# Queries and keys projected once per batch and brought into head order through scratch device memory

## The chip, the cores and the metric

One Trainium2 chip, 8 cores. Each core has two of the sixteen batches and all the weights; the cores exchange nothing. The metric is the device time of the slowest core in microseconds. The kernel before takes 202.64 us, the median of 3 runs (202.6 to 202.67).

## The reference

A transformer layer on x[16, 512, 128], in float32:

```python
q = (x @ Wq.T + bq).reshape(B, T, H, D)      # H = 16 heads, D = 8
k = (x @ Wk.T + bk).reshape(B, T, H, D)
v = (x @ Wv.T + bv).reshape(B, T, H, D)
scores = where(mask, -inf, einsum('bqhd,bkhd->bhqk', q, k) * attn_scale)
out = einsum('bhqk,bkhd->bqhd', softmax(scores), v) @ Wo.T + bo
x = layernorm(x + out)
# 8 experts, the two likeliest of each token, weighted:
x = layernorm(x + sum_e share_e(x) * (relu(x @ W1[e] + b1[e]) @ W2[e] + b2[e]))
```

## The kernel before

TensorE (PE) multiplies in two ways: plain float32, and the rounded type fp32r. So that scores keep their precision in fp32r, each number is split into a high part (the rounded value) and a low part (what the rounding left). A head has 8 numbers; in head order it fills 24 of 32 partitions: three copies of its 8 rows, of which one holds low parts, and two rows of ones (key side) for the maximum, which is subtracted through the same product. Four heads are a **group** (128 partitions), four groups a batch, eight groups a core.

**Projection before.** The weights `wqk` are laid out by the host in head order already, each head three times, so `project_qk` (L616, matmul L626) gives 128 partitions of one group at once, in two halves of 256 tokens. Queries and keys of 8 groups are 16 projections, 32 matmuls; a plain float32 matmul has two records in the trace, so that there are 64. ScalarE (ACT) rounds the result (`high_qk`, L860, L881), VectorE (DVE) or GpSimd (POOL) forms the difference (`stack_qk`, L1026 and L550), keys then go from `high` to their own tile `k_head` by 4 DMAs a group (`place_keys`, L472), queries into `q_base`. The first three groups are projected in the start-up, the others (`gg` 0 to 4 in `plan`) a matmul at a time in the slots of earlier groups.

**Attention.** A `slot` is a third of a head: 96 slots for 2 batches of 16 heads. In each slot PE issues, in this order, the scores of the slot (`score_unit`, L678), the scores for a maximum some 13 to 15 slots ahead (`max_unit`, L648), then what the table `plan` puts in the slot. ACT takes the exponential of the slot's scores (`exp_unit`, L910), then its stages of the plan; DVE the maxima (L1047); POOL the causal cuts (L541). Before a group's first score come `neg_max` (DVE, L1062 and L1063), `max_rows` (PE, L660 and L662) and `put_rows` (ACT, L900, writes `q_full`). The products with the values (`values`, L696) run one group behind. Each engine works strictly down its own list, and SyncE (SP) issues all DMAs down its list as well.

The eight banks of `ps` (PSUM): `ST` two for scores, `SM` two and `H` for maxima (`H` only in parts of the time), `PV` for the values' product, `Y` and `M` for the rest. A score unit waits for the exponential of two units before (`exp_done`).

**Expert weights.** SP issues `load_w2` (L452) after the start-up's `place_keys`, and then `load_w1` with the loads of `x_tok` and of the second batch's `xT` (L455 to L458). ACT splits w2 and w1 in eight pieces (`split_high`, L912, L916), the first in slot 8, behind that slot's exponential:

```python
    for i in range(W_PIECES):
        put(8 + 6 * i, "split_high", i)
        put(10 + 6 * i, "split_low", i)
    put(9, "residual_in", 0)
```

**Mix.** From slot 61 on the first batch's attention result is turned (`token_major`, `channels_T`), divided (`normalise`, DVE), projected (`project_out`, L738), added and normalised, then the experts of both batches follow until the end.

## Time and profile before

| | |
|---|---|
| median of 3 runs | 202.64 us |
| the profiled execution | 201.04 us, span of its slowest core 199.3 us |
| spans of the 8 cores | 187.3 to 199.3 us |
| busy, share of the span | PE 86%, DVE 72%, ACT 61%, POOL 43% |
| first score unit, last maximum | about 22.4 us, 104 us |

All rows are from the slowest core, core 5, in microseconds from the span's start. An engine's busy share is a mean over start-up (to 22 us), attention (22 to 120 us) and experts (120 to 199 us). PE's ends are modelled, so that "busy" is not the same as "at its peak". The clock column is the share of TensorE's full clock of 2.4 GHz that was granted: 0.50 is the level of 1.2 GHz.

### The profile page before, as it was taken

To read this page: it belongs to the slowest core of one execution; us is meant where nothing else is said; L and a number is where in the kernel's file an instruction comes from. 1 tells how busy PE (TensorE), PEld (TensorE's weight loads), DVE (VectorE), ACT (ScalarE), POOL (GpSimd) and SP (SyncE) were. 2 spreads that over 40 slices of the span, in tenths; PEclk is the share of its full clock that TensorE was granted. 3 is DMA by queue.
4 is the path that set the end of the run, shared out by engine and by line. 5 is a ranking of instruction groups with operands and counts; after the bars stand their busy time and mean duration, and the time that the engine had idled before them with its cause. 6 is when DMAs were issued, how large, how long until landed. Compare 5 with 4: busy or idle time off the path is not lost.

```text
span 199.3 us, 3350 instructions; the slowest of 8 cores (187.3 to 199.3 us)
## 1 busy us (share of the span) xinstructions
PE 172.0 (86%) x1051; PEld 116.3 (58%) x1051; DVE 142.8 (72%) x453; ACT 122.3 (61%) x233; POOL 86.3 (43%) x119
## 2 busy tenths in 40 slices
PE   4879975999999999999997999779679947999860
PEld 2758754667585766857544455537456833678630
DVE  3579799878789887788981040798987319799952
ACT  6296574868596785836656376635755609359711
POOL 8818036534566443231524122365705506358622
PEclk9999999999999999999997599999999995599996
DMA  4412797020200102000000004920000194001001
GB/s 81 133 26 66 168 273 235 2 54 3 53 0 18 39 0 56 0 3 0 2 0 5 0 0 90 264 74 0 0 0 0 38 206 186 0 0 54 0 3 54
DMA packets 6098, 10.89 MB, mean 55 GB/s; under 512 B 1008, under 2 KB 2288, under 8 KB 5824
## 3 DMA queue, kind: packets, MB, share of 16 engines
q1 hardware_dynamic: 6080, 10.67, 20.8%
q8 instruction: 9, 0.15, 0.3%
q14 instruction: 9, 0.07, 0.1%
HBM read 8.14 MB, written 0.56 MB: 44 GB/s over the span
## 4 chain that ended last, share of the span: by engine, by line
PE 55%; DVE 11%; issue 10%; DMA 7%; ACT 6%; POOL 5%; POOLq 1%; ACTq 0%; DVEq 0%
PE ps L678 12%; PE ps L696 11%; PE ps L648 9%; DMA sbc<-shares 6%; PE ps L626 6%; POOL k_head L592 4%; PE ps L782 4%; PE ps L797 3%; DVE ps L1047 3%; DVE hs L1162 2%; PE ps L662 2%; DMA shares<-scT 2%; PE ps L660 1%; ACT k_head L961 1%; PE ps L755 1%
## 5 line engine op out<-in xcount | busy, mean ns | idle before, releaser
L1047 DVE CUSTOM_DVE_ANT_0 ps<-ps,neg 128x512 f32<-128x512 f32 (+3 forms) x128 | 60.5, 512 | 13.4 <-PE ps L648 12.9
L910 ACT ACTIVATE probs<-ps 128x512 f32<-128x512 f32 (+1 forms) x96 | 49.0, 527 | 20.4 <-PE ps L678 20.1
L541 POOL TENSOR_SCALAR_AFFINE_SELECT probs<-probs 128x128 f32<-128x128 f32 x64 | 24.7, 406 | 63.3 <-ACT probs L910 63.3
L678 PE MATMUL ps<-q_full,k_head 128*128 128x512 f32 (+3 forms) x128 | 43.7, 386 | 1.1 <-ACT probs L910 0.6
L592 POOL TENSOR_TENSOR k_head<-hs,k_head 128x512 fp32r<-128x512 f32 x19 | 29.8, 1580 | 29.8 <-ACT k_head L961 29.7
L1162 DVE TENSOR_TENSOR hs<-hs,sbc 128x512 f32<-128x512 f32 x32 | 29.1, 943 | 17.1 <-DMA sbc<-shares 16.2
L648 PE MATMUL ps<-k_head,q_base 128*128 128x512 f32 (+3 forms) x128 | 37.1, 333 | 2.1 <-ACT k_head L991 1.2
L678 PEld LDWEIGHTS ps<-q_full,k_head 128*128 128x128 f32 x128 | 23.2, 194 | 19.9 <-ACT probs L910 10.2
L951 ACT ACTIVATE hs<-ps,packed 128x512 f32<-128x512 f32 x32 | 21.9, 686 | 10.5 <-PE ps L782 10.5
L797 PE MATMUL ps<-k_head,w2h 128*128 128x512 f32 x64 | 26.4, 422 | 2.0 <-DVE k_head L1155 1.0
L961 ACT ACTIVATE k_head<-hs 128x512 fp32r<-128x512 f32 x32 | 19.8, 626 | 13.0 <-DVE hs L1162 12.9
L696 PE MATMUL ps<-probs,v_aug 128*32 128x256 f32 (+2 forms) x384 | 27.3, 365 | 0.4 <-POOL probs L541 0.4
L648 PEld LDWEIGHTS ps<-k_head,q_base 128*128 128x128 f32 x128 | 21.9, 189 | 4.6 <-DVE q_base L1036 1.9
L626 PE MATMUL ps<-xT,wqk 128*128 128x256 f32 x64 | 21.1, 436 | 1.9 <-DMA xT<-xT_in 1.9
L1047 DVE DVE_READ_ACCUMULATOR2_ANT smax<- 128x1 f32 x128 | 18.0, 141 | 0.0
L797 PEld LDWEIGHTS ps<-k_head,w2h 128*128 128x128 f32 x64 | 12.5, 196 | 8.2 <-issue 3.5
L782 PE MATMUL ps<-y1h,w1h 128*128 128x512 f32 x32 | 14.0, 436 | 3.8 <-ACT hs L951 3.8
L626 PEld LDWEIGHTS ps<-xT,wqk 128*128 128x128 f32 x64 | 12.3, 215 | 4.1 <-DMA xT<-xT_in 2.7
L696 PEld LDWEIGHTS ps<-probs,v_aug 128*32 128x32 f32 x384 | 8.1, 109 | 10.9 <-issue 6.2
L782 PE MATMUL ps<-y1h,w1l 128*128 128x512 f32 x32 | 13.1, 410 | 0.0
L797 PE MATMUL ps<-k_head,w2l 128*128 128x512 f32 x32 | 13.1, 410 | 0.0
L782 PE MATMUL ps<-y1l,w1h 128*128 128x512 f32 x32 | 13.1, 409 | 0.0
(116 smaller groups left out, 218.5 us busy)
## 6 DMA issues: line engine op xcount, KB each, us to landing
sbc<-shares SPq DMA_DIRECT2D x16, 256.0 KB, 7.4
sbc<-w_in SPq DMA_DIRECT2D x2, 1024.0 KB, 9.3
k_head<-high SPq DMA_DIRECT2D x30, 64.0 KB, 2.0
wqk<-wqk_in SPq DMA_DIRECT2D x4, 128.0 KB, 4.6
xT<-xT_in SPq DMA_DIRECT2D x2, 256.0 KB, 6.0
x_tok<-x_tok_in SPq DMA_DIRECT2D x2, 256.0 KB, 9.6
out<-o_tok SPq DMA_DIRECT2D x4, 128.0 KB, 1.9
packed<-packed_in SPq DMA_DIRECT2D x1, 146.0 KB, 4.8
```

The costliest lines, as they stand in the source:

```text
L541: G.affine_select(out=v, in_=v, compare_op=ALU.is_ge, fill=0.0, base=0, pattern=pattern, channel_multiplier=-1).then_inc(causal, 1)
L592: G.tensor_tensor(hs_l[:, U % HB, :], hs[:, U % SB, :], hs_h[:, U % HB, :].bitcast(F32), ALU.subtract).then_inc(hs_l_done, 1)
L626: mm = nc.tensor.matmul(qk_bank(n)[1][:, at], wqk[:, g, w, :], xT[:, b, at], start=True, stop=True)
L648: mm = nc.tensor.matmul(max_bank(n)[1][:, at:at + P * (i + 1)], q_base[:, (NG * b + g) % 3, P * i:P * i + P], k_head[:, h, 0:P * (i + 1)], ...
L678: mm = nc.tensor.matmul(ST[n % 2][:, at:at + T - P * i], k_head[:, GH * g + j, P * i:P * i + P], q_full[:, (NG * b + g) % 2, P * i:T], sta ...
L696: mm = nc.tensor.matmul(PV[32 * j:32 * j + 32, q:end], v_aug[:, i, head_of(g, j), :], probs[:, n % 2, j, at:at + end - q], start=(piece == ...
L782: mm = nc.tensor.matmul(hidden_bank(U)[1], w[:, at:at + P], y[:, b, :], start=(k == 0), stop=(k == 2))
L797: mm = nc.tensor.matmul(y_bank(b)[1], w[:, C * u:C * u + C], h[:, U % HB, :], start=False, stop=(k == 2 and u == HU - 1))
L910: A(probs[:, gg % 2, j, at:at + width], ST[n % 2][:, 0:width], ACT.Exp).then_inc(exp_done, 1)
L951: A(hs[:, U % SB, :], hidden_bank(U)[1], ACT.Relu, bias=b1).then_inc(relu_done, 1)
L1047: ins = V.tensor_tensor_reduce(scores, scores, neg[:, T - P * (i + 1):T], 1.0, MASKED, ALU.add, ALU.max, smax[:, GH * g + j, i:i + 1])
L1162: V.tensor_tensor(hs[:, U % SB, :], hs[:, U % SB, :], sbc[:, u // 2, :], ALU.mult).then_inc(hs_done, 1)
```

## The change

- Only groups 0 and 1 of the first batch are still projected in head order (`STACKED_GROUPS` = 2). For the whole of a batch there is now `project_own`: queries and keys each in one projection of 128 channels (2 matmuls of 256 tokens each, weights `own`, packed by POOL from `wqk` in the start-up; bias `own_bias`, by 8 small DMAs of 32 numbers). The first batch's stand in the start-up where the third group's stood, the second's in slots 13 and 16.
- `split_own`: ACT writes the sum with bias twice (`base`, `own_high`), POOL the difference (`own_low`).
- `write_stack`: 3 DMAs for keys and 3 for queries write the parts (256 KB each) to the scratch tensor `stacks` in device memory. `read_stack`: for each group 4 DMAs for the keys and 4 for the queries (48 KB each) bring heads back, 24 partitions each, into `k_head` and `q_base`. `place_ones` puts the rows of ones by 4 DMAs.
- `Y` is now the third score bank (a score unit waits for the exponential of three units before), `H` the third bank of maxima throughout; what used `Y` in the first batch's mix uses `M` (`mix_bank`), and `token_major` and `project_out` move by up to two slots.
- DVE's `stack_qk` and ACT's `high_qk` of the later groups go.

```diff
--- before.py
+++ after.py
-    return 2 <= n < 2 * STARTUP_GROUPS
+    return n >= 2
...
@@ -80,11 +79,10 @@
 BEFORE_END = (89, 92, 94, 95, 95)
 LAG = 13
 ROWS_BEFORE = 2
-STARTUP_GROUPS = 3
+STACKED_GROUPS = 2
 PLACED_ON_SCALAR = (0, 1)
 W_PIECES = 8
 ZERO_STEPS = (2, 1, 1, GH)
-PROJECTED_FIRST = 6
 WARM_UPS = 4
@@ -111,20 +109,17 @@
         put(first + UNITS * GH - 1 - (AHEAD if gg else AHEAD_FIRST), "neg_max", gg)
         put(first - (ROWS_BEFORE if gg else 1), "max_rows", gg)
         put(first - (ROWS_BEFORE if gg else 1), "put_rows", gg)
-        n = gg + STARTUP_GROUPS
-        if n < B * NG:
-            for part, slots in ((0, (first, first + 1) if gg else (-1, -1)), (1, (first + 8, first + 11))):
-                for half in range(2):
-                    put(slots[half], "project_qk", 2 * n + part, half)
-                put(max(slots[1], 1), "high_qk", 2 * n + part)
-                put(max(slots[1], 1) + 2, "stack_qk", 2 * n + part)
-                if part == 0:
-                    put(max(slots[1], 1) + 2, "place_keys", n)
+        if gg >= NG:
+            put(max(first - UNITS * HEADS + UNITS * GH + 1, 18), "read_stack", gg)
         if gg:
             put_values(first + 2, gg - 1)
             if g % 2 == 0:
                 put(first + 8, "copy_pv", *divmod((gg - 1) // 2, 2))
+    for w, slot in ((1, 13), (0, 16)):
+        for half in range(2):
+            put(slot, "project_own", 1, w, half)
+        put(slot, "split_own", 1, w)
+        put(slot + 1, "write_stack", 1, w)
     put(-2, "project_v", 0)
     put(-1, "place_v", 0, 0)
     put(3, "place_v", 0, 1)
@@ -144,8 +139,8 @@
         for slot, stage in slots:
             put(slot, *stage[:1], b, *stage[1:])
-    mix(0, ((61, ("token_major", 0)), (61, ("token_major", 1)), (62, ("normalise", 0)), (63, ("normalise", 1)),
-            (65, ("channels_T",)), (66, ("copy_oT",)), (69, ("project_out",)), (69, ("first_norm",)),
+    mix(0, ((61, ("token_major", 0)), (63, ("token_major", 1)), (62, ("normalise", 0)), (64, ("normalise", 1)),
+            (65, ("channels_T",)), (66, ("copy_oT",)), (67, ("project_out",)), (68, ("first_norm",)),
             (70, ("first_stats", 0)), (72, ("first_stats", 1)), (74, ("first_deviation",)),
             (82, ("first_scaled", 0)), (77, ("first_scaled", 1)), (83, ("rows_T",)),
             (83, ("copy_rows",)), (82, ("split_rows",)), (86, ("logits",)), (85, ("copy_logits",)),
...
-        base = [probs[:, 1, n, 0:T] for n in range(2)]
+        base = [hs[:, n, :] for n in range(4)]
+        own_high, own_low = y1h, y1l
         hs_h, hs_l = k_head[:, 0:HB, :], k_head[:, HB:2 * HB, :]
         KEYS, QUERIES = (0, 1), 2
         ps = ctx.enter_context(nc.psum_tensor("ps", [P, 8, T], F32))
-        ST = [ps[:, 0, :], ps[:, 1, :]]
+        ST = [ps[:, n, :] for n in range(2)]
         SM = [ps[:, 2, :], ps[:, 3, :]]
         PV, H, Y, M = (ps[:, n, :] for n in range(4, 8))
...
-            if n < TWO_FROM:
-                return (("SM0", SM[0]), ("SM1", SM[1]), ("H", H))[n % 3]
-            if n < THREE_FROM:
-                return (("SM0", SM[0]), ("SM1", SM[1]))[n % 2]
-            return (("SM0", SM[0]), ("SM1", SM[1]), ("H", H))[(n - THREE_FROM) % 3]
+            return (("SM0", SM[0]), ("SM1", SM[1]), ("H", H))[n % 3]
+        def score_bank(n):
+            return (Y, ST[0], ST[1])[n % 3]
         def hidden_bank(U):
...
         def tiles(bank):
             return bank.rearrange("p (n c) -> p n c", n=NT)
         def v_bank(b):
-            return (("PV", PV), ("Y", Y))[b]
+            return (("PV", PV), ("M", M))[b]
...
-            if n < 2 * STARTUP_GROUPS:
-                return (("Y", Y), ("H", H), ("ST0", ST[0]), ("ST1", ST[1]), ("PV", PV), ("M", M))[n]
-            return (("Y", Y), ("H", H))[n % 2]
+            return (("Y", Y), ("H", H), ("ST0", ST[0]), ("ST1", ST[1]))[n]
+        def own_bank(b, w):
+            return ("PV", PV) if b == 0 and w else ("M", M)
+        def own_order(b, w):
...
         shares = nc.dram_tensor("shares", (B, E, T), F32, kind="Internal").ap()
...
             sp.dma_start(wvo[:, :, :], wvo_in).then_inc(wvo_loaded, 16)
+            rows = packed_in.rearrange("(j r) c -> j r c", r=ROWS)[:, 0:D, :]
+            for g in range(NG):
+                for w, column in ((0, BQ), (1, BK)):
+                    sp.dma_start(own_bias[GH * D * g:GH * D * (g + 1), w:w + 1],
+                                 rows[:, :, column + g:column + g + 1],
+                                 allow_slow_non_contiguous=True).then_inc(own_bias_loaded, 16)
...
+            def place_ones():
+                for g in range(STACKED_GROUPS, NG):
+                    sp.wait_ge(keys_zeroed[g], ZERO_STEPS[g])
+                for j in range(GH):
+                    at = ROWS * j + SPLIT * D
+                    heads = k_head.rearrange("p (g h) t -> p g h t", h=GH)[at:at + 2, STACKED_GROUPS:NG, j, :]
+                    sp.dma_start(heads.bitcast(F32), high[at:at + 2, KEYS[0], :].bitcast(F32).unsqueeze(1).broadcast_to(
+                        [2, NG - STACKED_GROUPS, T])).then_inc(ones_in, 16)
+            def write_stack(b, w):
+                for s in range(SPLIT):
+                    part, ready = ((own_high, own_high_done), (own_low, own_low_done))[int(s == 2 - w)]
+                    sp.wait_ge(ready, own_order(b, w))
+                    sp.dma_start(stacks[b, w, :, s], part[:, w, :].bitcast(F32)).then_inc(stack_out[2 * b + w], 16)
+            def read_stack(n):
+                b, g = divmod(n, NG)
+                if n == STACKED_GROUPS:
+                    sp.wait_ge(ones_in, 16 * GH)
+                sp.wait_ge(stack_out[2 * b + 1], 16 * SPLIT)
+                if b:
+                    sp.wait_ge(st_done, UNITS * (HEADS * (b - 1) + GH * (g + 1)))
+                for j in range(GH):
+                    sp.dma_start(k_head[ROWS * j:ROWS * j + SPLIT * D, GH * g + j, :].bitcast(F32),
+                                 stacks[b, 1, GH * g + j].rearrange("s d t -> (s d) t")).then_inc(keys_in[GH * g + j], 16)
+                sp.wait_ge(stack_out[2 * b], 16 * SPLIT)
+                if n < 3:
+                    sp.wait_ge(stack_zeroed, 1)
+                else:
+                    sp.wait_ge(sm_done, UNITS * GH * (n - 2))
+                    sp.wait_ge(mr_done, n - 2)
+                for j in range(GH):
+                    sp.dma_start(q_base[ROWS * j:ROWS * j + SPLIT * D, n % 3, :].bitcast(F32),
+                                 stacks[b, 0, GH * g + j].rearrange("s d t -> (s d) t")).then_inc(queries_in[g], 16)
             def spread(b):
                 sp.wait_ge(scT_copied, b + 1)
...
-            for g in range(STARTUP_GROUPS):
+            for g in range(STACKED_GROUPS):
                 place_keys(g)
-            stages = {"load_w2": load_w2, "load_w1": load_w1, "place_keys": place_keys, "spread": spread, "store": store}
+            place_ones()
+            for w in (1, 0):
+                write_stack(0, w)
+            for n in range(STACKED_GROUPS, NG):
+                read_stack(n)
+            stages = {"load_w2": load_w2, "load_w1": load_w1, "write_stack": write_stack, "read_stack": read_stack,
+                      "spread": spread, "store": store}
             for slot in range(SLOT_FIRST, SLOT_END):
                 run(stages, slot)
...
             G.memset(k_head[:, GH:2 * GH, :].bitcast(F32), 0.0).then_inc(keys_zeroed[1], 1)
+            for g in range(NG):
+                pool.wait_ge(wqk_loaded[g], 16)
+            pool.wait_ge(wq_scaled_done, NG)
+            for w in range(2):
+                G.tensor_copy(own[:, w, :].rearrange("p (g j d) -> p g j d", g=NG, d=D),
+                              wqk.rearrange("p g w (j r) -> p g w j r", r=ROWS)[:, :, w, :, 0:D]).then_inc(own_copied, 1)
+            pool.wait_ge(packed_loaded, 16)
+            pool.wait_ge(own_bias_loaded, 16 * 2 * NG)
+            G.tensor_tensor(own_bias[:, 0:1], own_bias[:, 0:1], packed[:, SCALE:SCALE + 1], ALU.mult).then_inc(own_bias_set, 1)
+            G.memset(q_base[:, 2, :].bitcast(F32), 0.0).then_inc(stack_zeroed, 1)
             G.memset(lgT[:, :], 0.0).then_inc(lgT_set, 1)
             def causal_head(n):
@@ -549,6 +626,16 @@
                 low = high[:, KEYS[gg % len(KEYS)] if w else QUERIES, :]
                 G.tensor_tensor(low if w else q_base[:, gg % 3, :], base[n % 2], low.bitcast(F32),
                                 ALU.subtract).then_inc(stack_pool_done, 1)
+            def split_own(b, w):
+                pool.wait_ge(own_base_done, own_order(b, w))
+                pool.wait_ge(own_high_done, own_order(b, w))
+                if b:
+                    pool.wait_ge(stack_out[w], 16 * SPLIT)
+                G.tensor_tensor(own_low[:, w, :], base[2 + w], own_high[:, w, :].bitcast(F32),
+                                ALU.subtract).then_inc(own_low_done, 1)
             def residual_in(b):
...
+            def project_own(b, w, half):
+                pe.wait_ge(xT_loaded[b], 16)
+                pe.wait_ge(own_copied, 2)
+                if half == 0:
+                    take(own_bank(b, w)[0], (own_high_done, own_order(b, w)))
+                at = slice(half * T // 2, (half + 1) * T // 2)
+                mm = nc.tensor.matmul(own_bank(b, w)[1][:, at], own[:, w, :], xT[:, b, at], start=True, stop=True)
+                if half == 1:
+                    mm.then_inc(own_done, 1)
             def project_v(b):
...
+                    if NG * b + g < STACKED_GROUPS:
+                        pe.wait_ge(*stacked(2 * g + 1))
+                    else:
+                        pe.wait_ge(queries_in[g], 16 * GH * (b + (g >= STACKED_GROUPS)))
                 if u == 0:
                     pe.wait_ge(keys_in[h], 16 * (b + 1))
...
                 if j == 0 and u == 0:
                     pe.wait_ge(rows_put, NG * b + g + 1)
-                if n >= 2:
-                    pe.wait_ge(exp_done, n - 1)
+                if n >= 3:
+                    pe.wait_ge(exp_done, n - 2)
                 for i, at in KEY_UNITS[u]:
-                    mm = nc.tensor.matmul(ST[n % 2][:, at:at + T - P * i], k_head[:, GH * g + j, P * i:P * i + P],
+                    mm = nc.tensor.matmul(score_bank(n)[:, at:at + T - P * i], k_head[:, GH * g + j, P * i:P * i + P],
                                           q_full[:, (NG * b + g) % 2, P * i:T], start=True, stop=True, skip_group_check=True)
                 mm.then_inc(st_done, 1)
...
                 pe.wait_ge(scT_copied, b + 1)
+                if b == 0:
+                    pe.wait_ge(exp_done, SLOT_ATTEND - 2)
                 nc.tensor.matmul(y_bank(b)[1], ident_r[:, :], y1h[:, b, :], start=True, stop=False)
                 nc.tensor.matmul(y_bank(b)[1], ident_r[:, :], y1l[:, b, :], start=False, stop=False)
...
-                    if n - 2 >= 2:
-                        act.wait_ge(*stacked(n - 2))
                     A(base[n % 2], qk_bank(n)[1], ACT.Identity, bias=bias[:, w, g:g + 1]).then_inc(base_done, 1)
                 A(high[:, buffer, :], qk_bank(n)[1], ACT.Identity, bias=bias_lo[:, w, g:g + 1],
                   scale=packed[:, LO_Q + w:LO_Q + w + 1]).then_inc(high_done, 1)
+            def split_own(b, w):
+                act.wait_ge(own_bias_set, 1)
+                act.wait_ge(own_done, own_order(b, w))
+                if b:
+                    act.wait_ge(stack_out[w], 16 * SPLIT)
+                A(base[2 + w], own_bank(b, w)[1], ACT.Identity, bias=own_bias[:, w:w + 1]).then_inc(own_base_done, 1)
+                A(own_high[:, w, :], own_bank(b, w)[1], ACT.Identity, bias=own_bias[:, w:w + 1]).then_inc(own_high_done, 1)
```

SP's list in the start-up, from the load of `wvo` to the loads that follow the start-up (`sbc<-w_in` is first w2, then w1; `high`, `y1h` and `y1l` hold parts of keys and queries). Before:

```order
L449 DMA wvo<-wvo_in 128x256
L472 DMA k_head<-high 32x512 [waits keys_zeroed0,stack_done]
L472 DMA k_head<-high 32x512
L472 DMA k_head<-high 32x512 [waits keys_zeroed1,stack_pool_done]
L472 DMA k_head<-high 32x512 x3
L472 DMA k_head<-high 32x512 [waits keys_zeroed2,stack_pool_done]
L472 DMA k_head<-high 32x512 x3
L452 DMA sbc<-w_in 128x2048
L455 DMA x_tok<-x_tok_in 128x512
L456 DMA xT<-xT_in 128x512
```

With the change, from behind the keys of group 1:

```order
L503 DMA k_head<-high 2x2x512 x3
L511 DMA stacks<-y1h 16x8x512 [waits own_high_done]
L511 DMA stacks<-y1l 16x8x512 [waits own_low_done]
L511 DMA stacks<-y1h 16x8x512 [waits own_high_done] x3
L511 DMA stacks<-y1l 16x8x512 [waits own_low_done]
L523 DMA k_head<-stacks 24x512 [waits stack_out1,ones_in]
L523 DMA k_head<-stacks 24x512 x3
L533 DMA q_base<-stacks 24x512 [waits stack_zeroed,stack_out0]
L533 DMA q_base<-stacks 24x512 x3
L523 DMA k_head<-stacks 24x512 [waits stack_out1]
L523 DMA k_head<-stacks 24x512 x3
L533 DMA q_base<-stacks 24x512 [waits mr_done,sm_done,stack_out0]
```

The load of w2 stood behind the ten `place_keys` DMAs of the start-up; it now stands behind six of them, the 4 of ones, 6 writes to `stacks` and 16 reads from it.

ACT's list around the first piece of w2 (L910 and L1016 are exponentials), before:

```order
L910 ACTIVATE probs<-ps 128x512 [waits st_done] x2
L910 ACTIVATE probs<-ps 128x256 [waits st_done]
L916 ACTIVATE w2h<-sbc 128x512 [waits w2_loaded]
L910 ACTIVATE probs<-ps 128x512 [waits st_done] x2
L900 ACTIVATE q_full<-ps 128x512 [waits mr_done]
L910 ACTIVATE probs<-ps 128x256 [waits st_done]
L881 ACTIVATE high<-ps,bias_lo,packed 128x512 [waits stack_pool_done,qk_done]
```

and with the change:

```order
L1016 ACTIVATE probs<-ps 128x512 [waits st_done] x2
L1016 ACTIVATE probs<-ps 128x256 [waits st_done]
L1022 ACTIVATE w2h<-sbc 128x512 [waits w2_loaded]
L1016 ACTIVATE probs<-ps 128x512 [waits st_done] x2
L1006 ACTIVATE q_full<-ps 128x512 [waits mr_done]
L1016 ACTIVATE probs<-ps 128x256 [waits st_done]
```

The piece of w2 kept its place: nine exponentials of group 0 ahead of it, the last three and `q_full` of group 1 behind it.

## Rows read from the trace of the kernel before

**Rows 1.** The page: busy time by engine; the chain that ended last, by line.

```profile
PE 172.0 (86%) x1051; PEld 116.3 (58%) x1051; DVE 142.8 (72%) x453; ACT 122.3 (61%) x233; POOL 86.3 (43%) x119
...
PE ps L678 12%; PE ps L696 11%; PE ps L648 9%; DMA sbc<-shares 6%; PE ps L626 6%; POOL k_head L592 4%; PE ps L782 4%; PE ps L797 3%; DVE ps L1047 3%; DVE hs L1162 2%; PE ps L662 2%; DMA shares<-scT 2%; PE ps L660 1%; ACT k_head L961 1%; PE ps L755 1%
```

**Rows 2.** Windows: start:end, us, busy PE, PEld, DVE, ACT, POOL; clock, DMA share, GB/s.

```profile
45.20:57.04 11.84, 11.84 (x96) 7.75 (x95) 9.73 (x39) 8.76 (x19) 5.35 (x11) 1.00 0.10 24
57.04:68.88 11.84, 11.84 (x95) 7.74 (x95) 9.72 (x39) 9.13 (x19) 7.13 (x12) 1.00 0.10 24
```

**Rows 3.** The chain that ended last, projections of one group: start, us, what.

```profile
45.90 0.43 PE ps L626 x2
...
47.02 0.43 PE ps L626 x2
...
47.97 0.48 PE ps L626 x2
48.69 0.57 PE ps L696 x8
...
55.31 0.43 PE ps L626 x2
```

**Rows 4.** Timeline, the turn from one group to the next: start, us, engine, line.

```profile
45.64 0.60 ACT L900 ACTIVATE q_full<-ps 128x512 fp32r<-128x512 f32 x1 [0.36 <-PE ps L662]
...
46.29 0.50 PE L678 MATMUL ps<-q_full,k_head 128*128 128x512 f32 x1
```

**Rows 5.** Timeline of the start-up, POOL and SP's queue.

```profile
14.19 1.28 POOL L550 TENSOR_TENSOR high<-probs,high 128x512 fp32r<-128x512 f32 x1 [4.83 <-ACT high L881]
...
18.28 1.29 POOL L550 TENSOR_TENSOR q_base<-probs,high 128x512 fp32r<-128x512 f32 x1
...
20.75 0.57 SPq L452 DMA_DIRECT2D sbc<-w_in  x1
```

**Rows 6.** SP's issues by tile: count, then min/median/max ns of one.

```profile
L472 SPq DMA_DIRECT2D k_head<-high x30: 507/575/656, 11.4 to 76.9; - x30
...
L487 SPq DMA_DIRECT2D sbc<-shares x16: 320/430/910, 120.6 to 160.9; - x16
L478 SPq DMA_DIRECT2D shares<-scT x2: 289/324/359, 119.0 to 155.6; - x2
```

**Rows 7.** DMAs issued 20.00 to 21.30 us: KB each, us to landing; chain: a store in device memory.

```profile
sbc<-w_in SPq DMA_DIRECT2D x1, 1024.0 KB, 7.2
...
119.02 1.55 DMA shares<-scT
```

**Rows 8.** Windows with heavy DMA or an idle PE, columns as in rows 2.

```profile
160.00:163.00 3.00, 1.95 (x9) 1.24 (x7) 0.00 (x0) 0.00 (x0) 0.00 (x0) 1.00 0.99 223
163.00:165.70 2.70, 0.00 (x0) 0.00 (x0) 1.90 (x3) 1.22 (x3) 0.51 (x1) 0.89 1.00 276
165.70:175.00 9.30, 9.26 (x20) 5.88 (x21) 8.19 (x12) 5.66 (x11) 4.38 (x3) 0.50 0.13 50
...
30.20:32.90 2.70, 0.69 (x6) 0.49 (x4) 2.63 (x5) 1.05 (x2) 2.59 (x3) 1.00 0.90 312
...
107.00:113.50 6.50, 6.12 (x31) 2.65 (x29) 0.69 (x1) 2.90 (x6) 1.24 (x3) 0.51 0.01 4
```

**Rows 9.** Timeline of slots 8 to 12, ACT and the first score of group 1.

```profile
28.43 1.06 ACT L910 ACTIVATE probs<-ps 128x512 f32<-128x512 f32 x2 [0.99 <-PE ps L678]
29.39 0.62 ACT L916 ACTIVATE w2h<-sbc 128x512 fp32r<-128x512 f32 x1
...
34.47 0.50 PE L678 MATMUL ps<-q_full,k_head 128*128 128x512 f32 x1
```

**Rows 10.** The chain: maxima and values; the same values piece at the lower clock.

```profile
31.65 1.20 DVE nmax L1063
...
108.87 1.01 PE ps L696 x8
```

**Rows 11.** Waits from 33.40 to 81.57 us: us in total, times, longest.

```profile
PEld ps L678 <- ACT probs L910: 4.1, 12, 0.4
```

More of the change, by code:

```diff
@@ L71 @@
 UNIT_AT = ((0, T), (T, T), (2 * T, 2 * P))
-TWO_FROM, THREE_FROM = 21, 78
 AHEAD = 15
@@ L668, in score_unit @@
                 if n == 0:
-                    for m in range(2, 4):
+                    for m in (0, 2, 3):
                         pe.wait_ge(*stacked(m))
@@ L683, in values @@
                 n = NG * b + g
-                if n == 0 and piece == 0:
-                    pe.wait_ge(*stacked(4))
                 if piece == 0:
@@ L836, in _ @@
                     max_unit(n)
-                if slot - SLOT_FIRST < len(startup) - PROJECTED_FIRST:
-                    project_qk(*startup[PROJECTED_FIRST + slot - SLOT_FIRST])
+                later = slot - SLOT_FIRST
+                if later < 2:
+                    project_qk(2 * STACKED_GROUPS - 1, later)
+                elif later < 6:
+                    project_own(0, int(later < 4), later % 2)
                 elif slot < 0:
@@ L984, in _ @@
                       "copy_y": copy_y, "second_scaled": second_scaled}
-            for n in range(2 * STARTUP_GROUPS):
+            for n in range(2 * STACKED_GROUPS):
                 if n == 2:
```

94 lines of the change are left out of this document (50 added, 44 removed).

## The prediction

> **What bounds the kernel now.** I read the page first: PE is the busiest engine, and the chain that ended last is mostly its scores, values and maxima, with 6% in the projections L626 [rows 1]. The windows say where: two groups of attention in a row take 11.84 us each, PE is busy for all of it, DVE for 9.73 and 9.72, ACT for 8.76 and 9.13, at full clock (2.4 GHz) [rows 2]. So between about 33 and 95 us PE's own work sets the pace. The chain then shows the projections' price there, and the timelines of the start-up show SP's queue, which the change lengthens most. The question for each part is what ends last where it lies.
>
> **Projections that go.** A group's four projection matmuls stand in the chain at 0.43, 0.43, 0.48 and 0.43 us [rows 3]. Of the 40 records behind the start-up, 20 matmuls, two lay ahead of the first score and one in slot 8, where PE waits for other things soon after; I count them at nothing. Of the other 17, five stand in the last slot of a group, right ahead of the first score of the next. That score waits for q_full, which ACT has ready at 46.24 us; it starts at 46.29, and the projection at 45.90 (0.43 us) only filled the time [rows 3, 4]. The cover gone, the wait shows in its place: worth nothing. Twelve are left: 12 x 0.44 = 5.3 us less. The second batch's `project_own` is four matmuls of the same shape, 4 x 0.44 = 1.8 us more. **Sum -3.5 us**; -5.7 if all 17 count.
>
> In the start-up the numbers agree: twelve matmuls before, eight and four now, in the same places. ACT's pairs and POOL's differences there are of the old kinds. POOL's packing of `own`, the bias and one memset fall in its idle 4.83 us ahead of 14.19 [rows 5]: 0, up to +1 us if the eight small bias loads are late. DVE and ACT lose their later `stack_qk` and `high_qk`; both had room beside PE [rows 2], so that is worth 0.
>
> **SP's queue, and w2.** This is the large term. The load of w2 was issued at 20.75 us and landed 7.2 us later, at 27.95 [rows 5, 7]; ACT's first piece of it ran at 29.39 us without waiting for it [rows 9]. Now ahead of it:
> - the keys of group 1 can go when POOL's first difference ends, 14.19 + 1.28 = 15.5 us [rows 5]; four at 0.575 us [rows 6] end at 17.8, the four DMAs of ones, of the same kind, at 20.1;
> - six writes of 256 KB. The last parts are ready at 18.28 + 1.29 = 19.6 us [rows 5], so nothing holds them but SP; at 0.43 us each, the issue of a load of that size [rows 6], the last is out at 22.7. They move 1.57 MB. The trace shows 223 to 312 GB/s in loaded stretches [rows 8]: 5.0 to 7.1 us, behind the 1.55 us of a small store [rows 7]: all landed at 26.7 to 28.8 us. I take 27.7;
> - the four key reads of group 2 go out meanwhile, but its query reads wait for the queries' writes. Twelve reads remain behind 27.7 us. At 0.43 us (load from device memory) they end at 32.9; at 0.575 and the slower writes at 35.7, at 0.32 and the faster writes at 30.5 [rows 6].
>
> The last four reads also wait for `max_rows` of group 0, done by 22 us: covered. So w2 is issued at **32.9 us instead of 20.75** and lands 7.2 us later, **at 40.1** (37.7 to 42.9).
>
> The Trainium skill ("DMA: Bandwidth & Descriptors", "Anatomy of one DMA") fits a DMA as about 2.0 us plus the bytes over 436 GB/s. As an estimate by it the writes would be done at 20.1 + 2.0 + 3.6 = 25.7 us and w2 would land at 38.1, for a total 2.0 us less than mine. The stretches above stay under that rate, so I keep my own figure.
>
> ACT reaches the first piece of w2 in slot 8, near 29.4 us as before, and now stands there for 10.7 us. Behind it on ACT are the exponentials of slots 9 to 11 and q_full of group 1. PE can issue three more score units into three banks and then has nothing: score 12 needs q_full. When w2 has landed ACT needs 0.62 for the piece, 1.06 for two exponentials [rows 9] and 0.60 for q_full [rows 4], 2.3 us: score 12 starts at 42.4 us, where it started at 34.47 [rows 9]. **+7.9 us** (+5.5 to +10.7). The stall hides a gain as well: before, PE stood 2.0 us of 2.7 there [rows 8] for the maxima's negation on DVE, which took 1.20 us [rows 10] while POOL worked on the residual. Group 2's reads (keys and queries by about 32 us) are due in slot 9 or 10 and fall into the stall; xT of the second batch, some 7 to 8 us behind its issue at 34, is due in slot 13 near 43: just in time.
>
> **The clock.** PE is then idle for some 8 to 9 us. The trace shows what follows an idle PE: after a stretch of 2.7 us without a matmul the granted clock is 0.50 (1.2 GHz) for the next 9.3 us, with PE busy 9.26; another stretch, 107 to 113.5 us, has 0.51 [rows 8]. A values piece took 1.01 us there against 0.57 [rows 3, 10], 44% of the time lost. 6.5 x 0.44 = 2.9 us, a little less because ACT and POOL have arrears of their own to work off: **+2.7 us** (0 to +4.1, from 9.3 x 0.44).
>
> **Banks.** The first batch's mix now shares M: the second half of `token_major` waits for the first half's `normalise`, and `channels_T` stands one slot behind the other half's `normalise` instead of two. These are DVE steps behind a maximum in DVE's list. I put **+0.6 us** (0 to +2, one slot of each kind). The third score bank meets little here: in 48 us PE's weight loads waited 4.1 us for exponentials while PE itself was busy [rows 2, 11]. 0. The later reads of the second batch are issued ten slots and more ahead of their use: 0.
>
> **Sum.** 7.9 + 2.7 - 3.5 + 0.6 = **+7.7 us**. Against the profiled execution's 201.04 us that is 208.7; that execution was 1.6 us below the median, and 202.64 + 7.7 = **210.3 us**.
>
> **The rivals.**
> 1. *w2 comes in time, faster than before.* If w2 landed by 30.1 us, ACT would not stand, and score 12 would start 2.1 us earlier than before, since POOL's residual (x_tok comes behind w2) no longer meets DVE's negation and PE's 2.0 us go [rows 8, 10]. That gives 202.64 - 2.1 - 3.5 + 0.6 = 197.6 us. It turns on one thing: w2 issued by 22.9 us, i.e. writes and reads together some 10 us quicker than by the rows; or slot 8 reached later. For it: no row shows a 256 KB store. Against: twelve issues alone are 3.8 us at their quickest [rows 6]. Chance 0.12.
> 2. *Near the old time.* w2 lands at about 35 us, under my bound: score 12 at 37.3, +2.8, a shorter idle with a clock cost of 0.7. 202.64 + 2.8 + 0.7 - 3.5 + 0.6 = 203.2 us. Chance 0.13.
> 3. *The third bank pays.* If the 4.1 us of waits in four groups [rows 11] are real for PE, eight groups give back up to 8 us: 210.3 - 8 = 202.3 us. Against: PE is busy 11.84 of 11.84 us, and after values pieces its weight loads cannot come sooner anyway. Chance 0.09.
> 4. *The reads are late as well,* or the bias loads hold up POOL: above 215 us, chance 0.03.
>
> **Numbers.** The forecast has 0.63; its own bounds are 205 to 215 us. The range of **203 to 215** takes in rival 2 and leaves out rival 1, most of rival 3 and rival 4. What a measurement can tell from no change is 0.2%, 0.4 us. Faster: rival 1, half of rival 3, a little of rival 2: 0.18. The same 0.05. Slower 0.77.
>
> **What would show it.** ACT waiting some 10 us for the DMA of w2 ahead of its first w2 piece, with PE idle beside it and a granted clock of 0.50 after it; w2 issued near 33 us; a middle group of 10.5 us instead of 11.84; 32 records fewer of projections. I am wrong if w2 is issued before 28 us, if ACT's piece of w2 starts without a wait, if the clock stays at 1.00 behind the stall, or if a group stays near 11.8 us.

## The result and the profile after

The changed kernel takes **209.12 us** (median of four runs, 208.21 to 210.4) where the kernel before took 202.62 beside it (202.6 to 202.67). The ratio is 1.0306, with a 95% interval of 1.0242 to 1.0369: slower by 3.1%, 6.5 us. Some executions of any of these kernels are slower, with a lower granted clock on the cores of one die; ratios, intervals and means of spans below are over the others, medians and ranges over all. The profiled execution took 208.21 us, with a span of 206.5 on its slowest core, core 7; the profiled one of before took 201.04 us.

The page of the changed kernel: busy times; the granted clock in 40 slices of 5.16 us; the chain that ended last, by engine. They answer to [rows 1].

```profile
PE 168.5 (82%) x1019; PEld 113.6 (55%) x1019; DVE 136.1 (66%) x443; ACT 117.8 (57%) x227; POOL 87.7 (42%) x125
...
PEclk9999995558999999999979999999987998599998
...
PE 39%; DVE 13%; issue 12%; DMA 11%; ACT 8%; SPq 7%; POOL 3%; POOLq 1%; ACTq 0%; DVEq 0%
```

PE has 32 records fewer and is busy for 3.5 us less, and yet the span is longer. SP's own queue now holds 7% of the chain. The three 5s in the clock lie at 31 to 46 us, so that is where to look.

SP's queue in the changed kernel, on the timeline (start, us, engine, line, tiles, count):

```profile
21.41 0.59 SPq L511 DMA_DIRECT2D stacks<-y1l  x1
22.05 1.93 SPq L511 DMA_DIRECT2D stacks<-y1h  x3
24.03 0.79 SPq L511 DMA_DIRECT2D stacks<-y1l  x1
25.41 1.99 SPq L523 DMA_DIRECT2D k_head<-stacks  x4
27.84 2.55 SPq L533 DMA_DIRECT2D q_base<-stacks  x4
30.44 1.80 SPq L523 DMA_DIRECT2D k_head<-stacks  x4
32.35 1.74 SPq L533 DMA_DIRECT2D q_base<-stacks  x4
34.13 0.41 SPq L477 DMA_DIRECT2D sbc<-w_in  x1
```

The chain over the same stretch (start, us, what):

```profile
24.03 3.80 DMA stacks<-y1l
...
34.13 5.99 DMA sbc<-w_in
...
40.14 0.63 ACT w2h L1022
```

Read them together. The last write of a stack leaves SP at 24.8 and lands at 27.83; the query reads wait for it. Twelve reads later, w2 is issued, at 34.13 us where it was 20.75 [rows 5], and it lands 6.0 us after that. Of the 16.3 us from the end of group 1's keys, at 17.86, to w2, SP stood still for only 1.0 (24.82 to 25.41 and 27.40 to 27.84); its 26 issues of ones, writes and reads take the other 15.2.

Who waits for w2: the waits from 0 to 60 us (us in total, times, longest), then the timelines of ACT and of PE.

```profile
ACT w2h L1022 <- DMA sbc<-w_in: 11.8, 1, 11.8
...
PE ps L781 <- ACT q_full L1006: 8.0, 3, 6.8
...
PE ps L751 <- DMA q_base<-stacks: 3.7, 1, 3.7
```

```profile
40.14 0.63 ACT L1022 ACTIVATE w2h<-sbc 128x512 fp32r<-128x512 f32 x1 [11.85 <-DMA sbc<-w_in]
40.67 1.07 ACT L1016 ACTIVATE probs<-ps 128x512 f32<-128x512 f32 x2
41.63 0.60 ACT L1006 ACTIVATE q_full<-ps 128x512 fp32r<-128x512 f32 x1
```

```profile
31.88 0.80 PE L751 MATMUL ps<-k_head,q_base 128*128 128x512 f32 x1 [3.66 <-DMA q_base<-stacks]
...
42.28 0.80 PE L781 MATMUL ps<-q_full,k_head 128*128 128x512 f32 x1 [6.82 <-ACT q_full L1006]
```

ACT's program comes to the first piece of w2 and stands there for 11.85 us. The operation that PE needs, q_full, stands behind that piece and two exponentials on the same engine. So PE shows a wait for ACT, and ACT's own wait shows the DMA behind it. PE had already stood 3.66 us for the queries. Score 12 starts at 42.28 us; before it was 34.47 [rows 9].

Windows of the changed kernel, columns as in [rows 2]: the stall, group 1, two middle groups, group 5, group 6.

```profile
32.00:40.14 8.14, 3.46 (x12) 2.97 (x12) 2.12 (x8) 0.00 (x1) 0.00 (x0) 0.50 0.73 239
42.41:57.74 15.33, 14.50 (x94) 9.51 (x94) 8.68 (x33) 9.58 (x20) 8.65 (x13) 0.82 0.51 148
57.74:68.72 10.98, 10.32 (x86) 6.38 (x86) 8.46 (x35) 7.78 (x17) 5.91 (x11) 1.00 0.21 60
68.72:79.68 10.96, 10.30 (x86) 6.37 (x86) 8.46 (x35) 7.40 (x16) 6.78 (x11) 1.00 0.14 38
...
91.58:105.69 14.11, 12.41 (x105) 8.45 (x105) 10.24 (x41) 7.04 (x15) 3.08 (x8) 1.00 0.00 0
105.69:118.20 12.51, 11.20 (x81) 6.71 (x81) 8.76 (x38) 7.11 (x15) 5.27 (x11) 0.86 0.01 2
```

The clock is at its lower level (0.50, 1.2 GHz) in the stall and for the first 5 us behind it, which makes 0.82 as the mean of group 1, and that group takes 15.33 us. The middle groups take 10.97 where they took 11.84 [rows 2], and PE is no longer busy for all of it: 0.66 us of each is idle.

To see the whole, I took from the trace of each of the eight cores when q_full of each group is ready, and averaged. (A group runs from one such moment to the next; the table is worked out from the timelines of ACT.)

| stretch, mean of 8 cores, us | before | after | difference |
|---|---|---|---|
| start to q_full of group 1 (slots 0 to 11) | 35.02 | 42.08 | +7.06 |
| group 1 | 12.00 | 15.09 | +3.09 |
| groups 2 and 3 | 11.84, 11.83 | 10.98, 10.97 | -1.72 |
| group 4 | 12.70 | 11.92 | -0.78 |
| groups 5 and 6 | 12.62, 11.12 | 14.11, 11.73 | +2.10 |
| group 7's q_full to the end | 87.41 | 85.03 | -2.38 |
| span | 194.55 | 201.91 | +7.36 |

Group 6 needs a look core by core: it takes 10.97 or 10.98 us on four cores and 12.47 to 12.49 on cores 2, 3, 5 and 7, where the clock from 106 to 109 us is 0.50 to 0.61. In the kernel before it takes 11.11 to 11.13 on all eight.

### The profile page after: what moved, and what is told of

Read it like the earlier page. It is cut to its first block, busy times and chain, and to the rows that moved or that the text cites. A ratio compares the mean times of both kernels' runs of the same rounds, so it can differ in the third digit from the quotient of the medians.

```text
span 206.5 us, 3294 instructions; the slowest of 8 cores (198.0 to 206.5 us)
## 1 busy us (share of the span) xinstructions
PE 168.5 (82%) x1019; PEld 113.6 (55%) x1019; DVE 136.1 (66%) x443; ACT 117.8 (57%) x227; POOL 87.7 (42%) x125
## 4 chain that ended last, share of the span: by engine, by line
PE 39%; DVE 13%; issue 12%; DMA 11%; ACT 8%; SPq 7%; POOL 3%; POOLq 1%; ACTq 0%; DVEq 0%
PE ps L781 10%; PE ps L796 9%; PE ps L751 6%; DVE hs L1265 5%; DMA sbc<-shares 5%; PE ps L880 3%; DMA sbc<-w_in 3%; PE ps L898 2%; DVE k_head L1258 2%; SPq L533 2%; ACT q_full L1006 2%; DMA stacks<-y1l 2%; POOL k_head L679 2%; DVE ps L1150 1%; DMA shares<-scT 1%
## 5 line engine op out<-in xcount | busy, mean ns | idle before, releaser
L1016 ACT ACTIVATE probs<-ps 128x512 f32<-128x512 f32 (+1 forms) x96 | 48.2, 526 | 23.3 <-PE ps L781 23.0
L781 PE MATMUL ps<-q_full,k_head 128*128 128x512 f32 (+3 forms) x128 | 41.3, 373 | 9.6 <-ACT q_full L1006 9.6
L751 PE MATMUL ps<-k_head,q_base 128*128 128x512 f32 (+3 forms) x128 | 39.2, 350 | 5.7 <-DMA q_base<-stacks 3.7
L679 POOL TENSOR_TENSOR k_head<-hs,k_head 128x512 fp32r<-128x512 f32 x19 | 27.8, 1472 | 30.8 <-ACT k_head L1067 29.5
L781 PEld LDWEIGHTS ps<-q_full,k_head 128*128 128x128 f32 x128 | 24.3, 200 | 25.6 <-ACT q_full L1006 10.1
L1265 DVE TENSOR_TENSOR hs<-hs,sbc 128x512 f32<-128x512 f32 x32 | 28.6, 926 | 14.4 <-DMA sbc<-shares 14.2
L751 PEld LDWEIGHTS ps<-k_head,q_base 128*128 128x128 f32 x128 | 23.5, 202 | 8.7 <-DMA q_base<-stacks 4.0
L1067 ACT ACTIVATE k_head<-hs 128x512 fp32r<-128x512 f32 x32 | 19.8, 626 | 12.0 <-DVE hs L1265 11.8
L1258 DVE TENSOR_TENSOR k_head<-hs,k_head 128x512 fp32r<-128x512 f32 x13 | 12.0, 921 | 0.1
L880 PEld LDWEIGHTS ps<-y1h,w1h 128*128 128x128 f32 x32 | 6.3, 197 | 5.5 <-ACT hs L1057 3.8
```

The source lines that it names most:

```text
L679: G.tensor_tensor(hs_l[:, U % HB, :], hs[:, U % SB, :], hs_h[:, U % HB, :].bitcast(F32), ALU.subtract).then_inc(hs_l_done, 1)
L751: mm = nc.tensor.matmul(max_bank(n)[1][:, at:at + P * (i + 1)], q_base[:, (NG * b + g) % 3, P * i:P * i + P], k_head[:, h, 0:P * (i + 1)], ...
L781: mm = nc.tensor.matmul(score_bank(n)[:, at:at + T - P * i], k_head[:, GH * g + j, P * i:P * i + P], q_full[:, (NG * b + g) % 2, P * i:T], ...
L880: mm = nc.tensor.matmul(hidden_bank(U)[1], w[:, at:at + P], y[:, b, :], start=(k == 0), stop=(k == 2))
L1016: A(probs[:, gg % 2, j, at:at + width], score_bank(n)[:, 0:width], ACT.Exp).then_inc(exp_done, 1)
L1067: A(hs_h[:, U % HB, :], hs[:, U % SB, :], ACT.Identity).then_inc(hs_h_done, 1)
```

## The experiments

All the kernels below compute the whole reference. Each ran beside the kernel before on the same chip; each ratio is to that. Since the slowest core of a run varies, I also give the mean of the eight cores' spans against that of before in the same job. The changed kernel, 202.0 us by this mean, has only one execution of before beside it (+7.4); against the 195.0 to 196.2 of before in the three jobs below it is +5.8 to +7.0. I take +6.2, and so a difference of less than about 1 us from it can't be told from none.

### Is it w2's place in the queue?

**before_late_w2.** The kernel before, with the load of w2 held back. As SP works down its list, the loads behind it are late as well: x_tok, xT, w1 and the later keys. Up to 60 us PE waits for none of these.

```diff
             def load_w2():
+                sp.wait_ge(sm_done, 25)
                 sp.dma_start(w2, w2_in).then_inc(w2_loaded, 16)
```

> The kernel before with nothing changed but that SP waits for the 25th maximum unit before it issues w2, and so all loads behind it: w2 issued near 31 us instead of 20.75 and landed near 38 to 39. Theory A: ACT stands about 9 us in slot 8, score 12 starts near 41 instead of 34.5, the clock falls: +6.5 and +3, so 211 to 213 us. Rival B (a late w2 is harmless): 203 us.

Measured: 207.58 us (206.01 to 209.87), ratio 1.0339 (1.0212 to 1.0467), mean of cores +4.3. So late loads, without any of the change, cost most of what the change does, though less than the 9.5 us that I expected. The waits from 0 to 60 us, and the window of group 1:

```profile
ACT w2h L917 <- DMA sbc<-w_in: 7.9, 1, 7.9
```

```profile
42.43:55.87 13.44, 13.44 (x96) 9.00 (x94) 9.90 (x37) 8.86 (x18) 6.67 (x11) 0.89 0.33 107
```

ACT waited 7.9 us and not 11.8, and the low clock ended sooner: group 1 took 13.4, not 15.3. In this kernel PE had no wait for queries ahead of the stall.

**late_split.** The changed kernel, with the use of w2 moved behind group 1's q_full.

```diff
-        put(8 + 6 * i, "split_high", i)
-        put(10 + 6 * i, "split_low", i)
-    put(9, "residual_in", 0)
+        put(20 + 6 * i, "split_high", i)
+        put(22 + 6 * i, "split_low", i)
+    put(21, "residual_in", 0)
```

> The changed kernel with only the use of w2 and x_tok moved: the eight pieces of w (ACT and POOL) and the first residual each 12 slots later, loads where they were. Theory A (ACT's wait for w2 in slot 8 stopped attention): the 11.9 us wait of ACT goes, but xT of the second batch, which lands near 42 us behind w2, is due in slot 13 near 34 us, so PE then waits for it some 5 to 7 us. Net 1 to 3 us below the changed kernel: 206 to 208 us. Rival B (the wait for w2 is harmless, since the reads or PE's own work set the end): no change, 209 us. Rival C (w2 was all there was): the whole 8 us and the clock's 3 come back, 198 us.

Measured: 208.29 us (205.76 to 208.54), ratio 1.0287 (1.0177 to 1.0398), mean of cores +5.7. The wait for w2 is gone and score 12 starts at 35.59 us, and still nothing came back that can be told. The timeline of PE shows why:

```profile
35.59 0.79 PE L781 MATMUL ps<-q_full,k_head 128*128 128x512 f32 x1 [0.15 <-ACT q_full L1006]
...
42.60 2.08 PE L726 MATMUL ps<-xT,own 128*128 128x256 f32 x4 [4.84 <-DMA xT<-xT_in]
```

The second batch's xT, which `project_own` needs, stands two places behind w2 in the same queue. The stall in front had hidden it. I had called it "just in time"; that holds only while PE stands still.

**late_split_early_xT.** The same, and xT of the second batch loaded right after wvo.

```diff
             sp.dma_start(wvo[:, :, :], wvo_in).then_inc(wvo_loaded, 16)
+            sp.dma_start(xT[:, 1, :], xT_in[1]).then_inc(xT_loaded[1], 16)
```

> As late_split, and xT of the second batch loaded in the start-up right behind wvo. Theory A: nothing waits behind the big loads any more; what is left of the stall is PE's wait for group 2's queries, about 3.7 us near 28 to 32 us. Against the changed kernel 6 to 8 us of shift and 3 us of clock come back: 198 to 200 us, faster than before by 1 to 2%. Rival B: no change, 209 us. Rival D (the changed mix and the turns of groups cost more than the projections gave): about 203 us.

Measured: 200.81 us (199.85 to 201.57), mean of cores -2.0; no interval. With both late loads out of PE's way the slowdown is gone, some 8 us of it by the means. (The first residual, on POOL, moved with them, which has an effect of its own: see "Together".) What is left is the queries' wait, 2.3 us on PE, with a low clock behind it. Windows of its core 4:

```profile
34.75:38.00 3.25, 3.25 (x9) 2.88 (x10) 2.00 (x8) 1.41 (x3) 0.77 (x2) 0.50 0.89 292
38.00:42.00 4.00, 4.00 (x25) 2.01 (x25) 1.25 (x4) 2.15 (x5) 1.77 (x3) 0.70 1.04 333
42.00:50.02 8.02, 7.36 (x62) 4.74 (x61) 5.63 (x23) 5.75 (x12) 4.70 (x8) 1.00 0.79 258
```

**ones_early.** The changed kernel, with the four small DMAs of ones issued while SP waits for the second group's keys anyway.

```diff
-            for g in range(STACKED_GROUPS):
-                place_keys(g)
+            place_keys(0)
             place_ones()
+            place_keys(1)
```

> The changed kernel with the four DMAs of ones moved on SP's list from behind group 1's keys to ahead of them, where SP stood from 12.6 to 15.5 us. Nothing else. Theory A (SP's list up to w2 is the path of the stall): writes, reads and w2 come 2.8 us earlier, ACT waits 9.1 us instead of 11.9, and the whole is 2 to 3 us below the changed kernel, 206 to 207 us. Rival B (DMA bandwidth, not SP's list, sets when w2 lands): less than 1 us.

Measured: 207.48 us, ratio 1.0285 (1.0215 to 1.0354), mean of cores +5.2. SP's queue in it:

```profile
12.71 2.78 SPq L503 DMA_DIRECT2D k_head<-high  x4
...
32.11 0.41 SPq L477 DMA_DIRECT2D sbc<-w_in  x1
```

The ones take 2.78 us of SP, as in the changed kernel, but in a gap. w2 leaves 2.0 us sooner and ACT's wait falls from 11.8 to 8.9. By the means over the cores (+5.2) about 1 us of it reaches the end, where I had expected 2 to 3; the intervals of the two ratios overlap, so it is not shown that any of it does.

### What does the low clock cost?

**stall_kept_warm.** In the stall of the changed kernel PE runs matmuls whose results nobody reads.

```diff
+                if slot in (9, 11):
+                    pe.wait_ge(v_placed, 2)
+                    for n in range({9: 14, 11: 30}[slot]):
+                        keep_warm(PV)
```

> The changed kernel with 44 idle matmuls of 512 columns on the bank PV, 14 behind slot 9 and 30 behind slot 11, where PE stands. Theory A's clock term: the first group after the stall took 15.3 us at a granted clock of 0.50 for its first 5 us; with PE kept busy the clock stays at 1.00 and that group takes about 12.3 us, 3 us less in all: 206 us. Rival E (the group is long since ACT and POOL catch up, not through the clock): clock 1.00 but the time stays within 0.7 us of 209.

Measured: 208.42 us, ratio 1.0315 (1.02 to 1.0431), mean of cores +6.5. The idle matmuls outlasted the stall: score 12 started at 44.70 instead of 42.28. Group 1 was then quicker by as much:

```profile
44.70:57.45 12.75, 11.92 (x95) 7.78 (x93) 8.56 (x33) 9.28 (x19) 6.94 (x10) 1.00 0.49 142
```

**kept_warm_shorter.** The same with 14 and 18 of them.

> stall_kept_warm with 18 idle matmuls instead of 30 behind slot 11: the 30 ran on to 44.7 us, 2.3 us past q_full, and so hid the gain they brought (the group behind them took 12.8 us instead of 15.4). If that reading is right, score 12 starts near 42.5 us at a clock of 1.00, the group takes about 12.8 us and the whole is 2 to 3 us below the changed kernel: 206 to 207 us. If the clock is not what costs there: 209 us as before.

Measured: 207.89 us, ratio 1.0297 (1.0212 to 1.0382), mean of cores +5.2. Score 12 starts at 42.85, and the window is

```profile
42.85:55.65 12.80, 11.97 (x95) 7.83 (x93) 8.61 (x34) 9.32 (x19) 8.13 (x13) 1.00 0.58 167
```

The same group with the same work takes 15.33 us at a clock of 0.82 and 12.80 at 1.00: the low clock costs 2.5 us there (13.28 against 15.09 as the mean of eight cores, 1.8). Of the whole it gave back about 1 us by the means of the spans, where I had expected 2 to 3, and by the ratios nothing that can be told.

### What is a projection worth?

**before_double_later_proj.** The kernel before, with each projection record behind the start-up issued twice: four more pairs of L627 in a group, where the change takes four away.

```diff
-                mm = nc.tensor.matmul(qk_bank(n)[1][:, at], wqk[:, g, w, :], xT[:, b, at], start=True, stop=True)
+                for again in range(1 + (n >= 2 * STARTUP_GROUPS)):
+                    mm = nc.tensor.matmul(qk_bank(n)[1][:, at], wqk[:, g, w, :], xT[:, b, at], start=True, stop=True)
```

> The kernel before with each of the 20 later projection matmuls issued twice with the same result. If PE's own work sets the pace (the prediction), 18 of them lie behind the first score and each costs its 0.44 us: +7 to +8 us, 210 us. Rival (PE's busy time is only modelled and it is paced by DVE or ACT): under 4 us more, 206 us or less.

Measured: 210.13 us, ratio 1.0388 (1.0297 to 1.0479), mean of cores +7.1. Two middle groups:

```profile
51.85:65.13 13.28, 13.28 (x103) 9.34 (x102) 9.88 (x38) 9.33 (x19) 5.62 (x10) 1.00 0.09 20
65.13:78.42 13.29, 13.29 (x103) 9.35 (x102) 9.90 (x38) 8.97 (x18) 6.84 (x11) 1.00 0.09 22
```

Four pairs add 13.28 - 11.84 = 1.44 us, 0.36 each, and PE stays busy for all of it. Taking four away gave only 0.87, and 0.15 of that is the third bank's (next section). What is missing is seen at the turn from one group to the next in the changed kernel:

```profile
78.10 0.50 PE L763 MATMUL ps<-q_base,ident_r 128*128 128x512 f32 x1 [0.26 <-DVE nmax L1166]
...
79.68 0.50 PE L781 MATMUL ps<-q_full,k_head 128*128 128x512 f32 x1 [0.40 <-ACT q_full L1006]
```

Pairs that are gone had filled PE's time while DVE negated the maxima and ACT copied q_full; now PE waits for both, 0.66 us in a group.

### What do the banks cost and bring?

**after_two_score_banks.** The changed kernel with scores in two banks, as before.

```diff
         def score_bank(n):
-            return (Y, ST[0], ST[1])[n % 3]
+            return ST[n % 2]
...
-                if n >= 3:
+                if n >= 2:
-                    pe.wait_ge(exp_done, n - 2)
+                    pe.wait_ge(exp_done, n - 1)
```

> The changed kernel with the two score banks of before (a score unit waits for the exponential of two units before); Y is then unused in attention, the mix stays on M. If the third bank pays nothing (the prediction): 209 us, within 0.5. Rival (the third bank hides the exponential): 2 to 5 us more, 211 to 214 us, and groups of 11.5 us instead of 11.0.

Measured: 209.04 us, ratio 1.0322 (1.028 to 1.0364), mean of cores +6.6. The third bank can't be seen in the time. In the groups it can, just: as the mean of eight cores a middle group takes 11.13 us with two banks and 10.98 with three.

**after_two_banks_mix_on_Y.** From that, the first batch's mix, with its slots, and the second batch's values go to Y as before, which the scores no longer need.

```diff
         def turn_bank(b, half):
-            return (M, ST[1] if b == B - 1 else M)[half]
+            return (M, ST[1] if b == B - 1 else Y)[half]
...
         def y_bank(b):
-            return (("M", M), ("ST0", ST[0]))[b]
+            return (("Y", Y), ("ST0", ST[0]))[b]
...
         def v_bank(b):
-            return (("PV", PV), ("M", M))[b]
+            return (("PV", PV), ("Y", Y))[b]
```

> As after_two_score_banks, and the first batch's mix and the second's values back on Y, in the slots of before. The prediction put 0.6 us on the mix through M; the trace of the changed kernel shows PE waiting 0.9 us ahead of max_rows of group 6 for the sum on DVE that frees M, and a group of 14.1 us where the kernel before took 12.6. If M is the cause, this is 1 to 2 us faster than after_two_score_banks; if not, the same within 0.4 us.

Measured: 206.54 us, ratio 1.0198 (1.0142 to 1.0255), mean of cores +3.9; its interval and that of **after_two_score_banks** do not meet. Group 5, which holds the mix, takes 12.62 us instead of 14.12 and group 4, which holds the second batch's values, 11.54 instead of 12.07 (means of eight cores): 2.0 us. In group 5 of the changed kernel PE waits for DVE's steps that free M, on its timeline:

```profile
98.15 0.63 PE L826 MATMUL ps<-ident,o_tok 128*128 128x128 f32 x4 [0.37 <-DVE o_tok L1181]
...
104.14 0.47 PE L763 MATMUL ps<-q_base,ident_r 128*128 128x512 f32 x1 [0.93 <-DVE x_tok L1187]
```

The second row is not in the mix at all: it is the maxima's transpose of the next group, which needs M as well.

### Together

**late_early_mix_on_Y** joins the late use of w2, the early xT and the mix on Y.

> late_split_early_xT and after_two_banks_mix_on_Y together. If both effects are real and add: 1 to 2 us below late_split_early_xT, 197 to 199 us. If the mix is harmless: as late_split_early_xT.

Measured: 199.47 us (198.71 to 201.91), mean of cores -3.0; no interval. The queries still came 2.4 us late.

**all_fixes_ones_early** adds the earlier ones.

> late_early_mix_on_Y with the ones moved as in ones_early. There PE still waited about 2.4 us for group 2's queries and then ran group 1 in 15.3 us at a granted clock that had fallen to 0.50. With the queries 2.8 us earlier that wait should all but vanish, and the clock with it: group 1 in about 12.5 us. 2 to 4 us below late_early_mix_on_Y: 195.5 to 197.5 us, faster than before by 2.5 to 3.5%. If the clock falls all the same: 198 to 199 us.

Measured: **196.28 us** (195.39 to 197.43), ratio **0.9758** (0.9698 to 0.9818), mean of cores -4.5. This version beats both kernels. Its SP queue and its windows:

```profile
31.96 0.36 SPq L478 DMA_DIRECT2D sbc<-w_in  x1
```

```profile
22.00:46.00 24.00, 21.74 (x143) 15.06 (x142) 18.50 (x78) 16.60 (x35) 10.12 (x18) 1.00 0.75 248
32.76:45.46 12.70, 12.20 (x94) 7.83 (x94) 8.59 (x35) 9.10 (x19) 7.25 (x12) 1.00 0.95 330
```

w2 is as late as in **ones_early**, and nobody minds: PE is busy for 21.74 of the 24.00 us from 22 to 46, the clock stays at 1.00, and group 1 takes 12.70 us. q_full of group 1 is ready 2.3 us sooner than in the kernel before (32.73 against 35.02, means of eight cores).

Most of that last gain is not the change's but comes with the later residual. The negation of group 1's maxima on DVE, on the timelines of the kernel before and of this one:

```profile
30.30 1.32 DVE L1062 TENSOR_SCALAR nmax<-smax 128x16 fp32r<-128x16 f32 x1
30.30 1.27 POOL L556 TENSOR_TENSOR x_tok<-x_tok,bo 128x512 f32<-128x512 f32 x1
31.65 1.19 DVE L1063 SCALAR_TENSOR_TENSOR nmax<-smax,nmax 128x16 fp32r<-128x16 f32 x1
```

```profile
30.71 0.18 DVE L1167 TENSOR_SCALAR nmax<-smax 128x16 fp32r<-128x16 f32 x1
30.93 0.19 DVE L1168 SCALAR_TENSOR_TENSOR nmax<-smax,nmax 128x16 fp32r<-128x16 f32 x1
```

The two DVE operations take 2.5 us beside POOL's residual and w2's low part (1.3 to 2.5 on the eight cores, 2.0 as a mean), and 0.4 us on all eight where those come twelve slots later. That is 1.6 of the 4.4 us between the mean spans of the two profiled executions (194.55 and 190.16). The kernel before could move its residual and w2's pieces in the same way; no run here has it do so. So how much of the 2.4% belongs to projecting once per batch is open.

## Why the prediction was right, and where it was off

**w2's queue: right, and shown.** The forecast had w2 issued at 32.9 and landed at 40.1, ACT standing 10.7 us, score 12 at 42.4 us and +7.9. Measured: 34.13, 40.12, 11.85, 42.28 and +7.8 on the slowest cores (+7.06 as the mean). Two errors met, by luck: w2 was issued 1.2 us later and was 1.2 us quicker (6.0 against 7.2 [rows 7]). ACT stood longer than forecast because it came to the piece at 28.29, not at 29.4. The writes had all landed at 27.83, where I took 27.7, though their issues took 0.59 us and more instead of 0.43 and ended at 24.8 instead of 22.7; from there the twelve reads held SP for 6.3 us and not 5.2. A read takes 0.42 as I had it, but there is 0.04 between two of them, and one of the first took 1.30. **before_late_w2**, where late loads alone cost 4.3 us, and **late_split_early_xT**, where the slowdown is gone, show the cause from both sides.

That the queue is held by a wait on its head is also how the Trainium skill has it ("DMA: Bandwidth & Descriptors", "Anatomy of one DMA"): semaphore waits happen on the issuing sequencer, not in the DMA engines. The trace agrees: w2 waits for nothing, and yet goes out at 34.13, behind the reads. But of its delay only 1.0 us is such waiting, the rest SP's issues. The fit of the same section (2.0 us and the bytes over 436 GB/s) is for DMAs that GpSimd issues, and here SP issues them. As an estimate by it a 256 KB write takes 2.6 us; landings took 3.0 to 3.8 us here, up to six writes being on their way. My estimate by it had w2 landed at 38.1 us; it was 40.12, so the measurement is nearer to the bounds from the rows.

**The clock, +2.7: right in its place, not in the sum.** With PE kept busy group 1 takes 2.5 us less on the slowest core, 1.8 as a mean. But the whole gained about 1 us at most when that was taken away; where the rest went is open.

**Projections, -3.5: the term that was mis-sized.** The step that failed is "12 x 0.44 = 5.3 us less", three pairs of four in each group. A pair costs 0.36 and not 0.44 on PE's path, and the uncovered waits at the turn are larger than the one pair that I had written off for them. Measured, groups 2 to 4 give 2.5 us, and 3.0 without what M costs in group 4. Group 1 holds the second batch's `project_own`, four pairs at 0.36, so at full clock it would be 10.98 + 1.44 = 12.42 against 12.00 before. Net -2.6, of which up to 0.45 is the third bank's. "A middle group of 10.5 us" was wrong: it is 10.97.

**The mix through M, +0.6: mis-sized too,** and at the edge of the bound of 2. Moving it to Y gave 2.0 us back, 1.5 in group 5 and 0.5 in group 4. What I missed is that M is also the bank for the transposed maxima, so the next group's turn waits for DVE's sum, and that the second batch's values use M as well. Group 6, longer by 0.6 as a mean, is another matter: it is longer only on the four cores with a low clock there, and in **after_two_score_banks**, with the mix on M too, it takes 11.12 us.

**The third bank, 0:** right, within 0.15 us a group.

**The tail, which I did not forecast:** from group 7 to the end the changed kernel is 2.4 us quicker, though the change touches little there. So the sum owes its closeness to errors that cancel, which is luck: projections 0.9 us, the mix 1.4 and group 6's clock 0.6 worse than forecast, the stall with its clock 0.9 (9.7 against 10.6) and the tail 2.4 better. Without the tail the difference would be +9.7 and not +7.4. The clock of the kernel before, from its page, has two slices of 0.5 near the end where the changed one has a single one:

```profile
PEclk9999999999999999999997599999999995599996
```

In the variants this stretch took 84.9 to 87.3 us as a mean of eight cores, without a pattern that I could tie to an edit. Within one execution it varies far more, and with the clock: in the kernel before 82.1 us on core 2 at a clock of 0.99 and 93.0 on core 5 at 0.89, in the changed one 82.9 on core 6 at 0.99 and 88.5 on core 1 at 0.92. So at nearly full clock the two kernels take about the same time there, and the tail's 2.4 us are most likely where the low clock fell. No run varies that by itself, and it stays open.

**Rivals.** w2 in time (197.6) and near the old time (203.2) are excluded by its landing at 40.12, where they wanted 30.1 and about 35. The third bank that pays is excluded by **after_two_score_banks**. Of rival 4, reads late as well, a part was true: the queries came 3.7 us late, but inside the stall. POOL waited 0.5 us for the bias loads, at a time when it then stood idle for 1.9 us anyway, so they cost nothing.

## What to carry to other kernels

An in-order DMA queue is a place where work moves too: when something goes through device memory, list every load that stands behind it, and move either the loads or their first use. A wait on one engine hides the waits behind it, so mend it in a copy and look again before giving up on a change; here three more limits (xT, the queries, the bank M) lay behind the first, and with all of them mended the kernel is 2.4% faster than before instead of 3.1% slower. But give the old kernel the same repairs before you credit the idea: about a third of that gain goes with operations on POOL that the old kernel could have moved too. And before you count a removed instruction as a gain, look at what it covered: a turn with waits at its edges gives back only part.
